# Gated two-layer FFN kernel: chunk order of the first w1 product and of the convolution, and the last two steps of the pipeline

### Which function is being tuned?

```python
x: (64, 64, 256) float32                     # 4096 tokens; 8 groups of 512
# layer 0
y  = clip((x*styles) @ weight.T * dcoefs + bias, -256, 256)        # per batch element
h  = act_quant(y) @ weight_quant(w1).T                              # 256 -> 1024
h  = silu(depthwise_conv1d(h, conv_w, 3 taps over the sequence) + conv_b)
x1 = x + act_quant(h) @ weight_quant(w2).T                          # 1024 -> 256, scale by max over 1024
# layer 1, conditioned weight of rank 30
U  = (cond @ W_dec + b_dec).reshape(B, 257, 30)
h  = gelu((x1 @ (U[:, :-1] @ V) + U[:, -1] @ V) @ absmean(W_fc).T)  # exact gelu
out = x1 + layernorm(h, ln_w, ln_b) @ absmean(W_proj).T
```

### What does the change do?

Outside the loop's bounds as well as in it, TensorE now does the w1 chunks without the w2 product and fills between them: all eight chunks (with `modulated` after chunks 3 and 5), then both halves of the w2 product, then four fills, then the transposes of x1. ScalarE takes the middle tap of chunks 0 and 1 (before: 0) at the end of the previous step. The copy of the scale to `scale_b` is gone: VectorE reads it from PSUM, and what waited for the copy waits for the rounding. Steps 7 and 8 have orders of their own. In step 7 the w2 product comes after the fourth chunk and the x1 chain of group 6 runs between the later chunks; the first seven of eight chunks of group 6's first projected tile are put at its end. In step 8 there are no squares between the last gelus; they follow in a row, four of them in `cv`, and GpSimd adds the last two chunks, which TensorE sums with one matmul more per tile.

```diff
@@ -463,11 +463,11 @@
                 if d is not None:
                     keep_x1(d)
                 if e is not None:
-                    inverse_root(e, 0)
-                    inverse_root(e, 1)
-                if e is not None:
-                    inverse_root(e, 2)
-                    inverse_root(e, 3)
+                    for t in range(TT):
+                        inverse_root(e, t)
+                if b is None and d is not None:
...
@@ -544,8 +544,12 @@
 
                 n, p = num(g), g[1] % 2
                 act.wait_ge(gelu_done, HC * n + c + 1)
-                act.wait_ge(square_used, HC * n + c + 1)
-                nc.scalar.activation(square[:, c % 4, :], gelu[:, p, c, :], ACT.Square).then_inc(square_done, 1)
+                if isinstance(n, int) and n == FINAL and c >= 4:
+                    act.wait_ge(silu_done, HC * GROUPS)
+                    nc.scalar.activation(cv[:, c % 4, :], gelu[:, p, c, :], ACT.Square).then_inc(square_done, 1)
+                else:
+                    act.wait_ge(square_used, HC * n + c + 1)
+                    nc.scalar.activation(square[:, c % 4, :], gelu[:, p, c, :], ACT.Square).then_inc(square_done, 1)
 
             def take_x1t(g):
...
@@ -612,7 +609,7 @@
                 if setup == 0:
                     round_weight(1, "w2")
                 if b is not None:
-                    for c in range(1, 4):
+                    for c in range(2, 4):
                         centre_tap(num(b), c)
                     load_table(ACT.Silu)
                 if setup == 0:
...
                 if a is not None:
                     take_demod(a, 0)
                 for c in range(4, HC):
-                    if b is not None:
-                        silu(num(b), c - 4)
                     if c == 5 and a is not None:
                         take_demod(a, 1)
                     if b is not None:
+                        silu(num(b), c - 4)
+                    if b is not None:
                         centre_tap(num(b), c)
+                    if setup == FINAL and c == 5:
+                        take_x1t(d)
                     if e is not None and b is None and d is not None:
                         square_chunk(e, c)
                 if b is not None:
                     for c in range(4, HC):
+                        if setup == FINAL and c == 4:
+                            take_z(d)
+                        if setup == FINAL and c == 6:
+                            high_z(d)
                         silu(num(b), c)
                 if setup == 0:
...
@@ -638,9 +641,11 @@
                     round_weight(0, "w1")
                     weight_sum(1, "w2")
                     weight_sum(2, "fc")
-                if d is not None:
+                if d is not None and setup != FINAL:
                     take_x1t(d)
+                if b is not None and d is not None:
                     load_table(ACT.Gelu)
+                if d is not None and setup != FINAL:
                     take_z(d)
                     high_z(d)
                 if a is not None:
@@ -648,18 +653,20 @@
                 if d is not None:
                     for c in range(HC):
                         gelu_chunk(d, c)
-                        if b is None:
+                    if b is None:
+                        for c in range(HC):
                             square_chunk(d, c)
                 if b is not None:
-                    take_scale(b)
                     for t in range(TT):
                         if d is not None:
                             square_chunk(d, t)
                         if t == TT - 1 and a is not None:
                             centre_tap(num(a), 0)
+                            centre_tap(num(a), 1)
                         cast_hidden(b, t)
                 elif a is not None:
                     centre_tap(num(a), 0)
+                    centre_tap(num(a), 1)
 
             weight_sum(0, "w1")
             schedule(act, step)
...
@@ -886,12 +893,12 @@
             def hidden_quantise(g, tiles):
 
                 n = num(g)
-                dve.wait_ge(scale_ready, n + 1)
+                dve.wait_ge(scale_psum, n + 1)
                 wait_past(dve, hq_ready, TT * n)
                 for t in tiles:
                     at = slice(t * P, (t + 1) * P)
                     nc.vector.tensor_tensor(hq_int[:, at, :], hid[:, at, :],
-                                            scale_b[:, at].unsqueeze(2).broadcast_to([P, P, HC]), ALU.mult)\
+                                            gbank[0][:, at].unsqueeze(2).broadcast_to([P, P, HC]), ALU.mult)\
                       .then_inc(hq_rounded, 1)
 
             def residual(g, u):
...
@@ -928,7 +935,8 @@
                           .then_inc(square_used, 2)
                     else:
                         dve.wait_ge(square_used, 4 + HC * n + c)
-                        nc.vector.tensor_tensor(total, total, square[:, c % 4, :], ALU.add)\
+                        part = cv if isinstance(n, int) and n == FINAL and c >= 4 else square
+                        nc.vector.tensor_tensor(total, total, part[:, c % 4, :], ALU.add)\
                           .then_inc(square_used, 1)
 
             def ln_tile(g, t):
...
@@ -982,7 +990,11 @@
                         demodulate(a, c // 2)
                     if setup == 1 and c == 2:
                         decoder_last()
-                    if c in (5, 6) and d is not None:
+                    if c in (1, 2) and setup == FINAL:
+                        residual(d, c - 1)
+                    if c in (5, 6) and d is not None and setup != FINAL:
+                        if b is None and c == 5:
+                            add_squares(e, range(1, 5))
                         residual(d, c - 5)
                 if a is not None:
                     clip(a)
@@ -991,22 +1003,23 @@
                     combined_weight()
                 if setup == -1:
                     ternary(0, w1q[:, :, :], w1_quant)
-                if b is None and d is not None:
-                    add_squares(e, range(1, HC))
+                if setup == GROUPS:
+                    add_squares(e, range(5, HC))
+                if setup == FINAL:
                     split_z(d)
                 if e is not None:
                     ln_tile(e, 0)
                 if b is not None:
                     hidden_max(b, 0)
-                    if a is None:
-                        hidden_max(b, 1)
-                if b is not None and d is not None:
+                if b is not None and d is not None and setup != FINAL:
                     split_z(d)
                 if e is not None:
                     finish_tile(e, 0)
+                if setup == GROUPS:
+                    split_z(d)
                 if a is not None:
                     low_part(a, 0)
-                if b is not None and a is not None:
+                if b is not None:
                     hidden_max(b, 1)
                 if e is not None:
                     ln_tile(e, 1)
...
@@ -1019,25 +1032,30 @@
                     ternary(1, w2q[:, :, :], w2_quant)
                 if e is not None:
                     finish_tile(e, 1)
-                if b is None and d is not None:
-                    add_squares(d, range(1, 5))
                 if b is not None:
                     hidden_quantise(b, range(0, 2))
                 if e is not None:
                     ln_tile(e, 2)
-                if b is not None:
+                if setup == FINAL:
+                    hidden_quantise(b, range(2, 3))
+                    finish_tile(e, 2)
+                    hidden_quantise(b, range(3, TT))
+                elif b is not None:
                     hidden_quantise(b, range(2, TT))
                     if setup == 0:
                         norm_tables()
                 if b is None and e is not None:
                     finish_tile(e, 2)
                     if d is not None:
-                        add_squares(d, range(5, HC))
+                        add_squares(d, range(1, HC // 2))
                     ln_tile(e, 3)
+                    if d is not None:
+                        add_squares(d, range(HC // 2, HC - 2))
                     finish_tile(e, 3)
                 elif e is not None:
                     ln_tile(e, 3)
-                    finish_tile(e, 2)
+                    if setup != FINAL:
+                        finish_tile(e, 2)
                     finish_tile(e, 3)
 
             weight_scale(0)
...
@@ -1323,15 +1341,26 @@
                 n, p = num(g), g[1] % 2
                 pj = pbank[t % 2]
                 for c in chunks:
+                    if isinstance(n, int) and n == FINAL:
+                        pe.wait_ge(gelu_done, HC * n + c + 1)
+                    elif c == 0:
+                        pe.wait_ge(gelu_done, HC * n + HC)
                     if c == 0:
-                        pe.wait_ge(gelu_done, HC * n + HC)
```

(99 more changed lines are left out.)

### What does the profiler show before the change?

The page is one execution under the profiler, slowest core; times in us unless marked ns, Lnnn a source line. Parts: engine busy times, 40 slices in busy tenths (PEclk is TensorE's granted clock), DMA queues, the critical chain, the costliest instruction groups (busy, mean ns, idle before and its releaser), DMA issues. The chain is left out here.

```text
span 434.7 us, 6282 instructions
## 1 busy us (share of the span) xinstructions
PE 363.2 (84%) x1914; PEld 299.4 (69%) x1914; DVE 313.5 (72%) x611; ACT 284.2 (65%) x416; POOL 164.8 (38%) x181
## 2 busy tenths in 40 slices
PE   2728988987669889988998899889888988888996
PEld 1527887756457777777777777777777767577785
DVE  1584888859765888778877887788778867465442
ACT  1268692946596858785878587858885887554710
POOL 2022940071029413951395139513931294031111
PEclk9978998995688999999999999999999989998999
DMA  7980019100000000200020002000100010010011
GB/s 256 440 327 2 2 44 338 53 2 0 1 2 2 0 2 13 86 1 2 14 83 0 0 3 93 0 0 3 47 1 2 9 40 2 0 50 0 0 50 48
DMA packets 13415, 21.91 MB, mean 50 GB/s; under 512 B 1744, under 2 KB 10576, under 8 KB 12752
## 3 DMA queue, kind: packets, MB, share of 16 engines
q1 hardware_dynamic: 12816, 21.42, 13.8%
q10 hardware_dynamic: 576, 0.20, 0.3%
HBM read 17.42 MB, written 4.19 MB: 50 GB/s over the span
## 5 line engine op out<-in xcount | busy, mean ns | idle before, releaser
L1329 PE MATMUL pbank<-wst,gelu 128*128 128x258 f32 x512 | 129.1, 389 | 1.6 <-DVE xs L955 1.6
L1329 PEld LDWEIGHTS pbank<-wst,gelu 128*128 128x128 f32 x512 | 93.4, 192 | 13.8 <-issue 1.2
L408 POOL TENSOR_TENSOR rstd<-ln_stat,minus_half 128x1 f32<-128x1 f32 x32 | 23.1, 723 | 151.8 <-DVE ln_stat L946 151.8
L846 DVE SCALAR_TENSOR_TENSOR cv<-hbank,convw_s,cv 128x504 f32<-128x504 f32 x64 | 47.2, 739 | 42.7 <-ACT cv L516 42.1
L516 ACT ACTIVATE cv<-hbank,convb_s,convw_s 128x512 f32<-128x512 f32 x64 | 48.1, 776 | 39.7 <-PE hbank L1213 39.0
L523 ACT ACTIVATE hid<-cv 128x512 f32<-128x512 f32 x64 | 70.0, 1147 | 0.0
L1213 PE MATMUL hbank<-xq_hi,w1q 128*128 128x512 f32 x128 | 45.9, 441 | 6.9 <-DVE cv L854 5.2
L854 DVE SCALAR_TENSOR_TENSOR cv<-hbank,convw_s,cv 128x504 f32<-128x504 f32 x64 | 46.9, 733 | 0.0
L429 POOL TENSOR_TENSOR square_sum<-square_sum,square 128x512 f32<-128x512 f32 x36 | 46.1, 1280 | 1.8
L1213 PE MATMUL hbank<-xq_lo,w1q 128*128 128x512 f32 x128 | 41.8, 409 | 0.0
L593 ACT ACTIVATE hq<-hq_int 128x1024 bf16<-128x1024 int8 x32 | 36.2, 1130 | 7.2 <-DVE hq_int L893 7.2
(11 more groups left out here) (149 smaller groups left out, 608.3 us busy)
## 6 DMA issues: line engine op xcount, KB each, us to landing
xt_in<-in_x_t SPq DMA_DIRECT2D x8, 512.0 KB, 7.8
xs<-in_x SPq DMA_DIRECT2D x8, 512.0 KB, 8.0
xs<-in_dec_w SPq DMA_DIRECT2D x1, 3840.0 KB, 18.0
out<-xs SPq DMA_DIRECT2D x7, 512.0 KB, 3.0
hid<-in_w_t SPq DMA_DIRECT2D x2, 1024.0 KB, 10.3
gelu<-in_fc_t SPq DMA_DIRECT2D x1, 1024.0 KB, 11.3
gelu<-in_proj_t SPq DMA_DIRECT2D x1, 1024.0 KB, 19.2
modw_s<-in_mod_w SPq DMA_DIRECT2D x1, 256.0 KB, 3.1
```

Of the source, the lines that this page charges most:

```text
L846: nc.vector.scalar_tensor_tensor(out=o[:, :, 1:SEQ], in0=h[:, :, 0:SEQ - 1], scalar=convw_s[:, c, 0:1], in1=o[:, :, 1:SEQ], op0=ALU.mult, ...
L1329: nc.tensor.matmul(pj[:, 0:C + 2], gelu[:, p, c, t * P:(t + 1) * P], wst[:, c, :], start=(c == 0), stop=(c == HC - 1))
```

### How fast was the old version?

| | us |
|---|---|
| time, median of 3 | 435.22 |
| profiled execution, its own time | 436.64 |
| profiled execution, span | 434.7 |
| PE / DVE / ACT / POOL busy | 363.2 / 313.5 / 284.2 / 164.8 |
| first w1 matmul of step 6 / of step 7 | 300.15 / 343.64 |
| first w2 matmul of step 8 | 387.02 |
| start of the last projection's last product (line 1333) | 430.49 |
| granted TensorE clock, whole span | 0.947 |

### What was predicted before the run?

TensorE's list of work was taken as the bound, busy about nine tenths of each 43.5 us step. Gains of 12.5 + 1 + 2 + 5 = 20.5 us gave 415, near 416 us with order losses; 8 in 10 between 407 and 428.

### Faster or slower?

The edit saved 4.9% of the run time.

| | before | after |
|---|---|---|
| time, median, us | 435.43 (434.67 to 436.8, 4 runs) | 414.71 (412.81 to 422.6, 4 runs) |
| ratio after/before | | 0.9506, 95% interval 0.9455 to 0.9558 |
| profiled execution, own time / span, us | 436.64 / 434.7 | 413.72 / 411.6 |
| granted TensorE clock, whole span | 0.947 | 0.944 |
| PE / DVE / ACT / POOL busy, us | 363.2 / 313.5 / 284.2 / 164.8 | 360.2 / 311.0 / 280.7 / 162.7 |

What follows compares the result with a forecast made beforehand.

Steps and rivals of the forecast that it cites:

- The x1_t copy: ScalarE in step 6: with the w1 chunks in a row, this copy starts near 20.2 us into the step, not 23.6.
- A loop step: Steps 2 to 6: each shrinks by some 2.5 us, from 43.5 to about 41 us; five steps give 12.5 us.
- step 1: First step after step 0: gains perhaps 1 us.
- TensorE's two waits in a step: Step 6: 0.81 us for the demodulation copy, 1.77 us for the residual, both from the w2 product between w1 chunks.
- Three fills: Loop step: three fills, 1.3 us, move behind the clip, maxima and scale, which follow 3.4 us earlier.
- all other work stays the same: Loop step: apart from the moved fills the work is unchanged, so the step should shrink by some 2.5 us.
- Step 7: Group 6's x1 chain goes inside the convolution: gains 2 us, with 3.1 us of projection work brought forward.
- 5: Step 8: projection work brought forward and fewer waits, such as one of 1.79 us, give 5 us.
- the scale's earlier start: Step 7: the scale, which waited behind fc and a projection, comes about 5 us earlier; the maxima start no earlier.
- The way to a slower kernel: Six steps: TensorE waits 1.7 us for each of the last three chunks, 15 us in all, 450 us; slower 0.09.

### Why the time was right, and which terms were not

The main cause of the measured 5% is shown: between w1 chunks 5, 6 and 7 TensorE had the w2 product and four products of the projection. TensorE works in program order, so chunks 6 and 7 each waited behind some 2.5 us of that work, and with them ScalarE's taps and silus, the copy of x1_t, the maxima and the scale. With that work put back in steps 1 to 6 and nothing else changed, each loop step takes 42.6 us instead of 40.5, steps 1 to 6 together 11.2 us more (of the 18.6 us that they gained), and the kernel 423.9 us instead of 414.7. The next cause is the new order of steps 7 and 8: with their old order put back the kernel took 420.5 us, and the two steps 2.6 and 4.0 us more. Against both stands a loss of 5 to 8 us in step 0. That matmuls start and complete in program order, and that the queues of the other engines are strictly first in, first out, is also what the Trainium skill states (PSUM — Partial Sum Buffer, Engine vs sequencer instructions); the traces agree: before the change ScalarE stood idle 1.7 us twice for chunks 6 and 7, in front of which TensorE itself shows no wait.

Point by point, with what the prediction said:

- The x1_t copy was to start near 20.2 us into the step, not 23.6. Right: 19.65 us.
- A loop step was to shrink by some 2.5 us, five steps by 12.5, step 1 by 1. Too small: steps 3 to 6 shrank by 3.0 to 3.2 us, step 2 by 4.6, together 17.1 us; step 1 by 1.4. Before the change TensorE waited 3.18 us for the convolution in step 2, with a clock of 0.78 from 129 to 135 us; the prediction counted that step like the others.
- TensorE's two waits in a step (0.81 us for the copy of the modulation scale, 1.77 us for the residual) were both laid to the w2 product between the chunks. Half wrong. With the w2 product put back the 1.8 us came back and the 0.8 us did not. The trace puts that wait to the modulation product standing behind chunk 4 instead of chunk 5. With that product early again and the w2 product behind, though, a loop step was only 0.1 to 0.6 us longer, so the two gains do not add.
- Three fills were to move, and "all other work stays the same". The sum has no term for step 0, and this was what it lacked. There the second half of the modulation product now stands behind two decoder units, and the middle tap of chunk 1 in front of the rounding of w2. ScalarE waited 7.3 us, VectorE 8.5 us, TensorE 2 us, and TensorE then worked at a granted clock of 0.52 for 14 us. Step 0 went from 43.95 to 51.94 us, and to between 49.0 and 50.9 us in three other kernels with the same step 0. With the modulation product alone put back in step 0 it took 46.7 us and the kernel 409.1 us; with the tap alone put back 46.2 us and 408.6 us. By their ratios to the kernel before (0.938 and 0.941 against 0.951) the change as made gives away 4 to 6 us; the interval of the second, 0.934 to 0.948, overlaps that of the change, 0.946 to 0.956, and the first's does not.
- Step 7 was to give 2 us and step 8 5. Step 8 gave 5.4 us. Step 7 gave 5.9 us although 3.1 us of projection work was added to it. The prediction had counted the scale's earlier start (VectorE multiplies by it 29.9 us into the step instead of 36.2) and not what TensorE lost before: 6.9 us of waits (0.3 after), and matmuls at half rate behind the longest of them. With the old order kept in steps 7 and 8 alone, step 7 already fell to 40.2 us.
- The way to a slower kernel was that w1 chunks in a row leave TensorE waiting for the convolution. It did not happen in the loop: in step 6 the trace has no wait of TensorE's for the convolution, and step 2, where it had waited 3.18 us for it, now has waits of 1.73 and 0.48 us.

The predicted 416 us is near the measured 414.7 partly by luck: the underrated terms (4.6 us in steps 2 to 6, 3.9 in step 7) nearly equal what step 0 lost (8.0 us in the profiled execution), and they cancel. What is left open: of the 3.1 us a loop step gained, 0.9 us did not return with the w2 product. The trace puts it down to the wait of 0.8 us for the modulation scale; no kernel had the w2 product and the modulation product both back with the early tap kept, so this split is read, not tested. Nor was the w2 product put back without the four projection products.

### What carries over to other kernels?

Where one engine has most of the work and works in program order, as TensorE here, it is worth trying to let it first do what starts the longest chain on other engines, and only then independent work whose result is needed late. The gain is what the busiest engine no longer waits, not how much earlier the chain ends: here the x1_t copy came 3.9 us earlier, TensorE's waits in a step fell by 2.9 us (4.4 to 1.5), and the step by 3.1 us; with the w2 product and its fills put back these were 3.0, 2.0 and 2.2 us. When a loop's order is changed, read the setup and drain steps separately: the same line of code stands beside other work there. And what a wait costs depends on the waits beside it: measure each with the other already gone.

### What did the runs show of the hardware?

A wait of about 2 us in the middle of TensorE's work was in several places followed by a stretch at the lower clock. Step 0 after the change: idle 1.99 us, then granted clock 0.52 for 14.1 us, 16 decoder matmuls in 3.65 us instead of 1.98. Step 0 with the modulation product moved: idle 1.98 us, then 0.54 for 7.5 us. Step 7 before: idle 2.02 us, then 0.65 from 349.6 to 354.5 us. Near the same spots with shorter waits (1.08 us in step 0 with the tap moved, 0.43 and 0.48 us in step 7 with the old order), the clock stayed at 1.00. The length of the wait alone does not decide. In the changed kernel a wait of 2.26 us later in step 0 (at 58.4 us) was followed by 9.6 us at 1.00, while the same wait in the kernel with the old steps 7 and 8 was followed by 4 us at 0.50. The 1.77 us of a loop step before the change left the clock at 1.00, and behind a wait of 1.79 us in step 8 it was 1.00 for 2.0 us (396.4 to 398.4 us) and then 0.5 until 402 us. What decides is not shown by these runs. Nor is the length of the low stretch fixed: with the same step 0 and the same wait in front it was 14.1 us in one kernel's trace and some 7 us in another's, and the step took 51.94 and 49.07 us.

The Trainium skill (TensorE: Matmul & The Clock Gate, What's actually happening) has two levels, "the default state is throttled, and activity releases the throttle"; the traces agree on the two levels, with pairs of matmuls at 1.20 and at 0.63 us. A wait in TensorE's list can thus cost more than its length, and its removal can give back more.

VectorE's multiplication by the broadcast scale took 1.21 us a tile with the scale in PSUM and 1.22 us with it in SBUF, so leaving out ScalarE's copy costs VectorE nothing here.
